# Loads, rows of the shared expert, the turns of a sending stage and the order of one layer's chain rearranged in a four-layer mixture-of-experts kernel

## The diff under test

Six edits. The load of x moves from the first stage into the opening stage, behind the first load of gate and up words; ScalarE's first exponentials come ahead of the sigmoids of x, and DVE waits for the sigmoids only ahead of its first product with them. The shared expert's tiles become the last 16 of layer 0's table (experts' ends are set so), row n of it for token n: SyncE stores and loads these rows with plain transfers, GpSimd's indirect ones go from 5 to 4 a tile in both stages, and the zero fills leave that part out. In layer 1's sending stage the last four pairs of token tiles take 2, 2, 2 and 1 turns of the rounding, where before each pair had one turn and three turns followed. In the chain, the rounding of h on DVE, its copy on ScalarE and its transposes on TensorE come behind the rounding of t, the placing of rows and the down product; the first block of gate and up starts the next step instead of ending this one; the 24 scaled identities a step are shared out in five parts instead of four.

```diff
-def open_stage(nc, name, xT, x_in, hT, ident, f_dram, decay_of, bonus_of, factor_of, experts, packed):
+def open_stage(nc, name, x_dram, xT, x_in, hT, ident, f_dram, decay_of, bonus_of, factor_of, experts, packed):
...
             gate_up.load(sp, 0)
+            sp.dma_start(xT[:, :], x_dram).then_inc(x_in, 16)
             down.load(sp, 0)
...
+            act.preload_act_table_set(LN_EXP)
+            exponents(0, 0)
             act.preload_act_table_set(SIGMOID)
             act.wait_ge(x_in, 16)
             with act.Fori(0, TILES) as n:
                 tile = bass.ds(n * SEQ, SEQ)
                 act.activation(hT[:, tile], xT[:, tile], ACT.Sigmoid).then_inc(sigmoids, 1)
             act.preload_act_table_set(LN_EXP)
-            exponents(0, 0)
...
             clip(0, 0)
-            dve.wait_ge(sigmoids, TILES)
             def turn(i, first=False, last=False):
                 gate_up.unpack(dve, i)
                 if not last:
                     clip(i + 1, 0)
                 make_tmp(i, 0)
+                if first:
+                    dve.wait_ge(sigmoids, TILES)
...
+        self.shared = self.slots - TOKENS if total > routed else None
...
             then(dve.tensor_tensor_scan(ends[:, :], tiles_of[:, :], zero_e[:, :], 0.0, ALU.add, ALU.add))
+            if E > R:
+
+                dve.memset(ends[:, R - 1:R], float(r.tiles - TT))
+                then(dve.memset(ends[:, R:], float(r.tiles)))
             then(dve.tensor_tensor(base[:, :], ends[:, :], tiles_of[:, :], ALU.subtract))
...
-def send_turns(eng, tile_work, side, side_turn, turns=None):
...
     pairs = TT // 2
     if side is None:
         in_tiles(eng, tile_work, pairs)
         return
-
-    def both(i, third):
+    dense = pairs - 1
+    assert CT + 2 * (dense - CT) + 1 == side.TURNS
+
+    def with_down(i):
         for j in range(2):
             tile_work(i, j)
             side_turn(i, j, False)
-        if third:
-            side_turn(i, None, True)
-    both(0, True)
+        side_turn(i, None, True)
+
+    def with_four(i):
+        for j in range(2):
+            tile_work(i, j)
+            for k in range(2):
+                side_turn(2 * i - CT + j, k, False)
+    with_down(0)
     with eng.Fori(1, CT) as i:
-        both(i, True)
-    with eng.Fori(CT, pairs) as i:
-        both(i, False)
-    with eng.Fori(pairs, turns or side.TURNS) as i:
-        for j in range(2):
-            side_turn(i, j, False)
+        with_down(i)
+    with eng.Fori(CT, dense) as i:
+        with_four(i)
+    for j in range(2):
+        tile_work(dense, j)
+        side_turn(side.TURNS - 1, j, False)
...
+        first = 0 if r.shared is None else 1
+
+        @block.sync
+        def _(sp):
+            if side:
                 side.sync(sp)
+
+            def tile_work(i, j):
+
+                n = 2 * i + j
+                sp.wait_ge(row_kept, n + 1)
+                sp.dma_start(x_rows[bass.ds(r.shared + n * P, P), :], rows[j][:, :]).then_inc(shared_sent[j], 16)
+            if first:
+                in_tiles(sp, tile_work, TT // 2)
+                for j in range(2):
+                    sp.wait_ge(shared_sent[j], 16 * TT // 2)
...
-                after(dve, sent[j], 16 * K * i)
+                after(dve, sent[j], 16 * (K - first) * i)
...
-                after(act, sent[j], 16 * K * i)
+                after(act, sent[j], 16 * (K - first) * i)
+                if first:
+                    after(act, shared_sent[j], 16 * i)
                 act.activation(rows[j][:, :], ps[j][:, :], ACT.Copy).then_inc(row_kept, 1)
...
             def tile_work(i, j):
                 pool.wait_ge(row_kept, 2 * i + j + 1)
                 s.apart(pool, kept, 2 * i + j + 1)
-                for k in range(K):
+                for k in range(first, K):
                     off = bass.IndirectOffsetOnAxis(ap=picked[j][:, k:k + 1], axis=0)
                     pool.indirect_dma_start(x_rows, off, rows[j][:, :], None).then_inc(sent[j], 16)
...
-            send_turns(pool, tile_work, side, lambda i, j, down: None if down else side.gather(pool, i + 1, j),
-                       side.TURNS - 1 if side else None)
+            def side_turn(i, j, down):
+                if not down and not (isinstance(i, int) and i + 1 == side.TURNS):
+                    side.gather(pool, i + 1, j)
+            send_turns(pool, tile_work, side, side_turn)
             for j in range(2):
-                pool.wait_ge(sent[j], 16 * K * TT // 2)
+                pool.wait_ge(sent[j], 16 * (K - first) * TT // 2)
...
+        @block.sync
+        def _(sp):
+            def tile_work(i, j):
+                n = B * i + j
+                sp.wait_ge(picks_ready, n + 1)
+                sp.dma_start(got[j][:, 0, :], y_rows[bass.ds(r.shared + n * P, P), :]).then_inc(shared_in[j], 16)
+            in_tiles(sp, tile_work, TT // B, B)
...
         def _(pool):
             def tile_work(i, j):
                 s.apart(pool, picks_ready, B * i + j + 1)
-                for k in range(K):
+                for k in range(1, K):
                     pool.indirect_dma_start(got[j][:, k, :], None, y_rows,
                                             bass.IndirectOffsetOnAxis(ap=picked[j][:, k:k + 1], axis=0)).then_inc(fetched[j], 16)
             in_tiles(pool, tile_work, TT // B, B)
...
-                dve.wait_ge(fetched[j], 16 * K * (i + 1))
+                dve.wait_ge(shared_in[j], 16 * (i + 1))
                 dve.tensor_scalar(acc[j][:, :], got[j][:, 0, :], w[j][:, 0:1], None, ALU.mult).then_inc(step, 1)
+                dve.wait_ge(fetched[j], 16 * (K - 1) * (i + 1))
                 for k in range(1, K):
                     dve.wait_ge(step, K * n + k)
                     dst = total[j] if k == K - 1 else acc[j]
...
-    SHARES = tuple(zip((0, 4, 6, 18), (4, 6, 18, PARTS * K)))
+    SHARES = tuple(zip((0, 4, 8, 10, 18), (4, 8, 10, 18, PARTS * K)))
     PAIR = 2 * STEPS
-    KEPT, CHOSEN, POSITIONS, PLACED = 1, 5, 12, 17
...
             def gate_up(i, b):
                 pe.wait_ge(qh_kept, i + 1)
                 after(pe, t_done, NB * i + b - 1)
-                if b == 1:
-                    after(pe, route_step, PLACED * (i - 2) + POSITIONS)
                 if b == 2:
                     after(pe, route_step, PLACED * (i - 1) + KEPT)
...
                     turn_total(step)
                 if real(step - 1):
+                    gate_up(step - 1, 0)
                     gate_up(step - 1, 1)
                 if real(step - 2):
                     logits(step - 2)
...
                 if real(step - 1):
                     turn_t(step - 1, 0)
                     turn_t(step - 1, 1)
+                    down(step - 1)
                 if real(step):
                     turn_qh(step)
-                if real(step - 1):
-                    down(step - 1)
-                if real(step):
-                    gate_up(step, 0)
                 if real(step - 1):
                     turn_y(step - 1)
...
                 if real(step):
                     sigmoid_in(step)
+                if real(ahead):
+                    scale_idents(ahead, SHARES[0])
                 if real(step - 1):
                     gate(step - 1, 0)
                     gate(step - 1, 1)
                 if real(ahead):
-                    scale_idents(ahead, SHARES[0])
+                    scale_idents(ahead, SHARES[1])
                 if real(step - 2):
                     keep_rows(step - 2)
                 if real(step - 1):
                 if real(step - 2):
                     exponents(step - 2)
                 if real(ahead):
-                    scale_idents(ahead, SHARES[1])
+                    scale_idents(ahead, SHARES[2])
                 if real(step - 1):
                     spread(step - 1, t_round, t, spread_t, tinv20, t_spread)
-                if real(step):
-                    spread(step, h_round, hs, spread_h, hinv20, h_spread)
                 if real(ahead):
-                    scale_idents(ahead, SHARES[2])
+                    scale_idents(ahead, SHARES[3])
                 if real(step + 1):
                     keep_total(step + 1)
                 if real(step - 1):
                     keep_qt(step - 1, 0)
                     keep_qt(step - 1, 1)
                 if real(step):
+                    spread(step, h_round, hs, spread_h, hinv20, h_spread)
                     keep_qh(step)
                 if real(ahead):
-                    scale_idents(ahead, SHARES[3])
+                    scale_idents(ahead, SHARES[4])
                 if real(step - 1):
                     sigmoid_out(step - 1)
...
                     range_of(i, t_round, t, tmax, tscale[i % 2], tinv, tinv20)
+                if real(step - 1):
+                    i = step - 1
+                    rounded(i, t_round, t_spread, t, spread_t, moved_t, tinv, qt, qt_turned, 2 * i)
+                if real(step - 2):
+                    place(step - 2)
                 if real(step):
```

(33 more changed lines are left out.)

## What the kernel has to compute

```python
x = x + L0_ffn(cond(x, f))   # 16 experts in FP4, top 4, and one shared expert that every token uses with weight 1
x = x + L1_ffn(cond(x, f))   # 64 experts in bf16, top 8
x = x + L2_ffn(cond(x, f))   # dense, float8 rounding of rows: quantize h, gate and up, t = silu(g) * u, quantize t, down
x = x + L3_ffn(cond(x, f))   # 64 experts, top 8, capacity 64 rows each

def cond(r, f):              # nf, nb, df, db: scans of exp(f)*f and exp(f), forward and backward
    return sigmoid(r) * (nf + nb - ek * f + euk * f) / maximum(df + db - ek + euk, 1e-8) * (0.8 + 0.2 * tf)
def ffn(x):                  # layers 0, 1 and 3
    w, idx = top_k(softmax(x @ gate_w.T), K); w = w / sum(w)
    return sum(w_k * (silu(x @ gate[idx_k]) * (x @ up[idx_k])) @ down[idx_k])   # layer 0: + the shared expert
```

## The kernel as it stood

| | |
|---|---|
| measured, median of 3 (lowest, highest) | 3358.04 us (3354.89 to 3363.59) |
| profiled execution | 3358.82 us, span 3357.2 us |
| busy share of the span | PE 66%, DVE 62%, POOL 45%, ACT 37%, PEld 34% |
| granted TensorE clock, mean | 0.811 |
| DMA | 558.57 MB, mean 166 GB/s |

### Profiler output for the unedited kernel

The page is one execution under the profiler, slowest core; times in us unless marked ns, Lnnn a source line. Parts: engine busy times, 40 slices in busy tenths (PEclk is TensorE's granted clock), DMA queues, the critical chain, the costliest instruction groups (busy, mean ns, idle before and its releaser), DMA issues. The chain is left out here.

```text
span 3357.2 us, 45624 instructions
## 1 busy us (share of the span) xinstructions
PE 2214.6 (66%) x8917; PEld 1142.6 (34%) x8936; DVE 2074.2 (62%) x3354; ACT 1231.0 (37%) x2532; POOL 1516.3 (45%) x1778
## 2 busy tenths in 40 slices
PE   2444521999999999814111288888566766559996
PEld 0111110555555555412110144444233333323332
DVE  6999620888888888665774355656377677611111
ACT  2111001444444444301010277777566666311111
POOL 0000035665665656472277266667625454222332
PEclk8666655999999999956555599989778888779998
DMA  5666765575666755367433475554643231069996
GB/s 161 156 156 152 224 245 199 172 196 157 207 191 176 208 164 133 97 197 276 164 129 112 119 229 187 187 186 150 179 124 106 62 78 48 11 160 251 262 271 173
DMA packets 227936, 558.57 MB, mean 166 GB/s; under 512 B 73988, under 2 KB 99205, under 8 KB 220299
## 3 DMA queue, kind: packets, MB, share of 16 engines
q1 hardware_dynamic: 157915, 353.62, 35.1%
q0 software_dynamic: 63024, 191.40, 20.6%
q10 hardware_dynamic: 6912, 12.59, 1.0%
HBM read 636.95 MB, written 289.52 MB: 276 GB/s over the span
## 5 line engine op out<-in xcount | busy, mean ns | idle before, releaser
L1710 PE MATMUL tiles_ps_g<-tiles_wgu,tiles_xgT 128*128 (+1 forms) x2056 | 619.9, 438 | 27.6 <-ACT tiles_xgT L1757 13.2
L1729 PE MATMUL tiles_ps_y<-tiles_wd,tiles_midT 128*128 (+2 forms) x1222 | 514.9, 539 | 0.5
L1710 PEld LDWEIGHTS tiles_ps_g<-tiles_wgu,tiles_xgT 128*128 128x128 f32 (+2 forms) x2056 | 283.0, 144 | 226.1 <-issue 104.3
L2030 POOL TENSOR_TENSOR all_hT<-all_hT 128x512 f32<-128x512 f32 x192 | 326.2, 1709 | 55.9 <-DVE all_hT L1955 48.4
L1678 POOL DMA_DIRECT2D l_y_rows<-tiles_y x289 | 162.3, 562 | 297.0 <-DVE tiles_y L1832 276.7
L913 POOL DMA_INDIRECT l_x_rows<-send_rows,send_picked x208 | 212.8, 1023 | 138.9 <-DVE send_picked L881 75.9
L1710 PE MATMUL tiles_ps_u<-tiles_wgu,tiles_xgT 128*128 x776 | 266.1, 486 | 0.0
L1095 POOL DMA_INDIRECT l_x_rows<-chain_rows,chain_picks x128 | 133.0, 1039 | 273.6 <-DVE chain_run L1457 239.4
L1773 ACT ACTIVATE tiles_sil<-tiles_ps_g 128x384 f32<-128x384 f32 (+1 forms) x161 | 68.4, 425 | 490.6 <-PE tiles_ps_u L1710 315.3
L1729 PEld LDWEIGHTS tiles_ps_y<-tiles_wd,tiles_midT 128*128 128x128 f32 (+2 forms) x1222 | 170.5, 151 | 161.3 <-issue 136.0
L1663 POOL DMA_INDIRECT out_rows<-tiles_y,tiles_ids x64 | 92.0, 1438 | 258.5 <-DMA out_rows<-tiles_y,tiles_ids 215.0
(11 more groups left out here) (325 smaller groups left out, 4731.7 us busy)
## 6 DMA issues: line engine op xcount, KB each, us to landing
tiles_wgu<-l_gate_up SPq DMA_DIRECT2D x97, 1536.0 KB
tiles_wd<-l_down SPq DMA_DIRECT2D x97, 768.0 KB
tiles_wgu<-l_gate_up_bf SPq DMA_DIRECT2D x192, 384.0 KB
l_x_rows<-route_zeros SPq DMA_DIRECT2D x24, 2048.0 KB
tiles_wgu<-in_l_gate_up SPq DMA_DIRECT2D x64, 768.0 KB
tiles_wd<-l_down_bf SPq DMA_DIRECT2D x192, 192.0 KB
l_gate_up<-open_gate_up_out SPq DMA_DIRECT2D x68, 384.0 KB, 6.9
tiles_xg<-l_x_rows SPq DMA_DIRECT2D x97, 256.0 KB, 3.0
```

Source lines behind the costliest of these rows:

```text
L1710: last = pe.matmul(ps[b][:, 0:hi - lo], xgT[t.j][:, kt, :], home(wgu, at, kt)[:, lo:hi], start=kt == 0, stop=kt == CT - 1)
L1729: last = pe.matmul(ps_y[t.j % 2][:, :], midT[t.j][:, c, :], home(wd, at, c), start=c == 0, stop=c == IC - 1)
L2030: add = lambda a, b: pool.tensor_tensor(a, a, b, ALU.add).then_inc(self.sums, 1)
```

## On the chip

Change in run time: -1.5%.

The changed kernel took 3306.69 us (median of 4 runs, 3304.18 to 3317.11) against 3359.26 us before (4 runs, 3354.89 to 3363.59): a ratio of 0.9849, 95% interval 0.9825 to 0.9874, so 52.6 us or 1.5% faster. The profiled run is the longest of the four (span 3315.5 us).

A forecast was written before the change was run, and what follows sets the result against it. No engine was taken to bound the whole kernel; each stage has its own last wait. The terms -8 - 9 - 20 - 17 - 25 + 23 sum to -56 us, giving 3302 us, between 3276 and 3322 us.

The forecast's parts named there:

- The start: Kernel start: with x loaded one stage later, the first activation (15.30 us) and first unpack (28.80 us) come about 8 us sooner: -8.
- The first routing: First routing stage: a sixth fewer zero fills end about 10 us sooner, so DVE's 9.17 us wait for the experts' row goes: -9.
- The first sending and the fetching: 16 of 80 indirect transfers leave GpSimd in each: sending, where GpSimd is the last wait, -20; fetching, DVE close behind, -17.
- Layer 1's sending: Second sending stage: rounding, which went on until 1880.43, moved beside the stores ends with them near 1852 plus some waiting: -25.
- The chain: Third layer's chain: ScalarE's later copy of h puts identities and table load ahead of both sigmoids; 1.5-2 us over 14 steps: +23.
- The strongest way to the other side: Chain: late copy of h holds TensorE as well as ScalarE, each step 6 us longer, +96 us against -79, or 3375 us.

## Review

### Why the prediction was right, and the two terms of it that were off

The forecast was 3302 us with a range of 3276 to 3322; measured were 3306.69 us against 3359.26, 52.6 us less. The main cause of the outcome: waits in five stages were shortened, by 77.8 us in all between the traces of the two kernels (5.4 at the start, 9.0 in layer 0's routing, 21.8 in its sending, 16.8 in its fetching, 24.8 in layer 1's sending), and about 31 us of that were given back by the older order of the chain. That leaves 47 us; the rest of the measured 52.6 is not put down to any edit. Stages that no edit touches vary by as much: the last stage took between 353.6 and 364.3 us in eight traces, 364.3 in the changed kernel's profiled run. The shared expert's rows alone, with the kernel otherwise as before, cut 48.7 us out of layer 0's routing, sending and fetching. With the old turns of layer 1's sending put back into the changed kernel, that stage took 262.0 us again instead of 236.5 and the whole 3333.70 us. With the chain put back, it took 611.0 us instead of 641.6 and the whole 3277.52 us.

That 3302 came within 5 us of the measured time is in part luck. By the pieces of the two traces the five gains and the chain make -44.9 us, 11 us short of the forecast -56: the gain of the start was too large by 2.6 us and the price of the chain too small by 8 to 10.

**The start, forecast -8 us: too large.** It was said that both the small loads and the first unpack come 8 us sooner once x is loaded later. The first activation did, from 15.30 to 7.03 us. But the first unpack came from 28.80 only to 23.43: DVE works on f ahead of it, and f came at 22.70 instead of 25.44, 2.7 us sooner. Nearly all of the other 2.6 us is DVE's wait for the sigmoids of x, 2.54 us in the kernel before, which went. f was issued 8.3 us sooner, but its load took 11.4 us from the issue instead of 5.8, now beside the 4 MB of x. The other loads around it are the same in both traces; no run took x alone away from beside it. The step that failed is that x was taken off one wait without asking which load it would meet next. The Trainium skill, "DMA: Bandwidth & Descriptors", "Queues, rings and completion order", says that each DMA engine goes round between the queues it has work for, a packet at a time. The trace fits that: the load of x was issued at 12.01 us, 0.7 us behind GpSimd's first issue of f, and f was there 8.7 us ahead of the first use of x, slowed but not put behind it.

**The first routing, forecast -9 us: right in size, though the wait did not go.** DVE waited 9.17 us for a row of expert numbers that makes a round trip through DRAM behind 60 us of zero fills at 421 GB/s. With a sixth fewer fills the full DMA stretch lasts 50 us, the row was there 9.0 us sooner, counted from the stage's start, and the stage is 9.0 us shorter. The wait is still 2.69 us, since DVE came to it 2.6 us sooner too, at a higher granted clock of TensorE (0.74 against 0.64).

**The first sending and the fetching, forecast -20 and -17 us: right.** GpSimd issues an indirect transfer every 1.3 us and sets the length of the sending; sixteen fewer took 21.8 us from it. In the fetching they took 16.8 us and not 20, as forecast, because DVE comes close behind: it waited 24.6 us in 16 waits for gathered rows before and 5.8 us in one wait after, and sets the pace now, at 5.7 us a tile. SyncE's plain transfers cost nothing that shows, and layer 0's tiles took 847.0 us in both traces.

**Layer 1's sending, forecast -25 us: right.** The rounding of the third layer's weights had gone on for 29 us behind GpSimd's last store of a row. Put beside the stores it ends ahead of them, at 1801.41 against 1810.72, and the stage is 24.8 us shorter. The stores pay for it: the last begins 208.8 us into the stage, where it began at 197.5. The stage does not end with either, though, but with the round trip of the scales through DRAM, which starts with the last rounding: 19.6 us from the issue of the store to that of the load, against 17.0 before.

**The chain, forecast +23 us: right in direction and in most of the mechanism, too small.** The forecast read 1.5 to 2 us a step over 14 steps, which is 21 to 28 us, and took 23. The steady step grew from 32.36 to 34.13 us, 1.8 us, and from the first range reduction of t to the last (the reduction finds the scale for rounding t, once a step) it is 505.8 us instead of 480.4, 25.4 more: that term held. Left out, without a reason, were the two ends of the chain. From the stage's first instruction to the first reduction, where the first gate and up product now comes behind the later rounding of h, it is 57.0 us instead of 51.7, and from the last reduction to the end of the piece 78.8 instead of 76.7. That makes +30.6 us beside the run with the old chain, +32.9 beside the kernel before.

**Why a step is longer: shown for three fifths.** The forecast was that six scaled identities (small matrices that ScalarE makes for TensorE) and a load of ScalarE's table, which used to fill a wait of ScalarE, would stand in the way once its copy of h came late. With the six moved ahead of ScalarE's copy of the combined rows, earlier in the step, and nothing else changed, the step fell to 33.06 us and the chain to 622.7, 18.9 of the 30.6 us. The rival, that TensorE's order sets the step, was tried in one part: with the first gate and up block alone put back to the end of the step, the step stayed at 34.05 us. The place of the down product ahead of the transposes of h was not tried alone. The four identities ahead of the first SiLU are not part of it: with them moved too the chain took 622.8 us. The last 12 us of the chain stay open. Some 4 us of them lie in the head (56.4 us to the first reduction with the six moved, 52.3 with the old chain). For the rest, 0.7 us a step, the trace of the run with the six moved shows DVE waiting 0.51 and 0.61 us for TensorE's first two blocks at the turn of the step, where the old order had the first block ready. The block was put back only while the identities still stood in the way, so this is a reading and not shown. A second candidate is TensorE's clock: the eleven matmuls of the down product averaged 4.38 us in the kernel before, 4.40 with the old chain put back, 4.62 with the six identities moved and 4.86 in the changed kernel, where the granted clock over one of them was 0.50. That is 0.2 of the 0.7 us and 0.5 of the 1.8. It does not carry over one for one: with the first block put back the product took 4.19 us and the step was no shorter. The six identities' 18.9 us hold 0.2 us a step of it too.

**The strongest way to the other side**, 6 us more a step, a chain held up by the late copy of h on TensorE as well, did not come; the step grew by 1.8. The copy waits behind the down product, but its first reader is the first gate and up block, which now starts only at the turn of the step: in the step shown the copy ended at 2589.06 us and the block began at 2590.64, without a wait for it.

### What to carry to other kernels

Where stages are parted by barriers, cut both traces at the stages' first instructions and price a change stage by stage. Six small edits that left the engines' busy time alone were forecast that way, four of the six terms within 2 us; the sum came within 5 us of the measured time, with luck. Filler work on an engine is free only as long as it fills a wait; when something ahead of it is moved, look up where the filler now stands, as six identities of 1.85 us in all cost 19 us over a chain of 16 steps, and moving them to an earlier place gave that back. Price a chain's head and drain beside its steady steps: they held 7 of the 33 us here. When a large load is moved off one wait, ask which other load it will share the DMA engines with.

### What the runs showed of the hardware that was not expected

The chain's steps alternate in the kernel before: 31.8 and 33.0 us. TensorE's timeline of two steps in a row shows the same eleven matmuls of the down product at two speeds:

```profile
2644.65 3.97 PE L1177 MATMUL chain_ps_y<-float_qdT,chain_qtT 128*128 128x512 bf16 x11
...
2676.61 4.90 PE L1177 MATMUL chain_ps_y<-float_qdT,chain_qtT 128*128 128x512 bf16 x11
```

The windows over them, TensorE alone (stretch, length, busy time, granted clock, DMA share, GB/s):

```profile
2644.60:2648.60 4.00, 4.00 (x16) 0.63 0.05 18
2676.40:2681.50 5.10, 5.10 (x16) 0.50 0.10 40
```

0.50 is the lower of TensorE's two levels, 1.2 of 2.4 GHz; the faster product had the higher one for a part of its time. In the changed kernel the product took 4.81 to 4.88 us in each of the eleven steady steps, and over one of them:

```profile
2583.00:2588.00 5.00, 4.83 (x13) 0.50 0.19 69
```

So in the changed kernel the down product had lost its share of the higher clock, and a step of such a chain is to be taken as a mean over several; the forecast took the period as about 32 us, and the mean is 32.36.

Two stores of scales, 11 KB and 2 KB, each a column across partitions made into a row in DRAM, took 17.0 us from the first one's issue until the load behind them could be issued, with DMA all but idle (a share of 0.09). Two windows of the kernel before, all engines:

```profile
1880.00:1897.00 17.00, 0.61 (x4) 0.35 (x4) 0.44 (x2) 0.60 (x1) 0.00 (x0) 0.50 0.09 1
1897.00:1906.00 9.00, 0.00 (x0) 0.00 (x0) 0.00 (x0) 1.11 (x1) 0.00 (x0) 0.50 0.53 193
```

A switch of ScalarE's table showed as 1.28 us in the chain and no more: six identities ended at 2590.80, the load began at 2590.82 and the sigmoid at 2592.11. The Trainium skill, "ScalarE: Activation LUTs", "What ACT_TABLE_LOAD costs", puts a switch at 1283 ns of load and some 1380 ns of drain, 2.66 us in all. The load agrees with the trace; the drain does not show here, and the measurement decides.
